# An LSTM step on one core: i and g change places, and f's sum takes two elements

### What does this kernel compute?

```python
xW = jnp.einsum('ntd,dg->ntg', x, Wx) + b
c0 = jnp.zeros_like(h0)

def step(carry, xw_t):
    prev_h, prev_c = carry
    a = xw_t + prev_h @ Wh
    i = jax.nn.sigmoid(a[:, :Hdim])
    f = jax.nn.sigmoid(a[:, Hdim:2 * Hdim])
    o = jax.nn.sigmoid(a[:, 2 * Hdim:3 * Hdim])
    g = jnp.tanh(a[:, 3 * Hdim:])
    next_c = f * prev_c + i * g
    next_h = o * jnp.tanh(next_c)
    return ((next_h, next_c), next_h)
...
return x + hs
```

### What does the change do?

f no longer uses three columns (zero and low part, high part with input) but two: its scan takes 2 elements per unit, and all three parts of the input are put into the second one. i takes the place of g as the gate whose parts a scan adds, and g that of i, with all added in PSUM and its tanh third. The last of o's three puts moves behind the third gate's matmuls. tanh of o is written where the scan for h's low part reads it, and the addition of 1 moves into that scan, so that VectorE's operation of L491 goes. The input product is reorganised by blocks of `BLOCK = 1` groups of 16 steps, with the same shapes as before.

```diff
-                put_beside(f_ps, F, u_next, True)
-                pe.wait_ge(g_sum_done, t + 1)
-                put_beside(g_ps, G, u_next, True)
+                put(f_ps[:, :, 1], F, u_next, True)
+                pe.wait_ge(i_sum_done, t + 1)
+                put_beside(i_ps, I, u_next, True)
...
                 pe.wait_ge(cell_in_done, 2 * (t + 1))
-                put_one(i_ps, I, u_next, True)
+                put(g_ps[:, :, 0], G, u_next, True)
                 pe.wait_ge(tanh_o_done, t + 1)
-                put_one(o_ps, O, u_next, True)
-                pe.wait_ge(h_hi_done, 2 * (t + 1))
+                put(o_ps[:, :, 0], O, u_next, True, range(2))
+                pe.wait_ge(h_hi_done, t + 1)
                 low_weights(f_ps, F)
-                low_weights(g_ps, G)
-                high_part(i_ps, w_hi, I, last=1)
+                low_weights(i_ps, I)
+                high_part(g_ps, w_hi, G, last=1)
                 pe.wait_ge(h_lo_done, t + 1)
                 both_parts(f_ps, F).then_inc(f_done, 1)
-                both_parts(g_ps, G).then_inc(g_done, 1)
-                high_part(i_ps, w_hi, I, first=1)
-                high_part(i_ps, w_lo, I)
-                low_part(i_ps, I).then_inc(i_done, 1)
+                both_parts(i_ps, I).then_inc(i_done, 1)
+                high_part(g_ps, w_hi, G, first=1)
+                high_part(g_ps, w_lo, G)
+                low_part(g_ps, G).then_inc(g_done, 1)
+                put(o_ps[:, :, 0], O, u_next, False, range(2, X_PARTS))
                 high_part(o_ps, w_hi, O)
...
-                act.wait_ge(g_sum_done, t + 1)
-                act.activation(scan_plus[:, :, 0:2], g_sum.unsqueeze(2).to_broadcast([P, N, 2]), ACT.Tanh, scale=unscale_reg)\
-                   .then_inc(tanh_g_done, 1)
-                act.wait_ge(i_done, t + 1)
-                act.activation(scan_i, i_ps.rearrange("p m j b -> p (m j b)"), ACT.Tanh, scale=unscale_reg)\
-                   .then_inc(cell_in_done, 1)
+                act.wait_ge(i_sum_done, t + 1)
+                act.activation(scan_i, i_sum, ACT.Tanh, scale=unscale_reg).then_inc(tanh_i_done, 1)
+                act.wait_ge(g_done, t + 1)
+                act.activation(scan_plus[:, :, 0:2], g_ps.rearrange("p m j b -> p (m j b)")
+                               .unsqueeze(2).to_broadcast([P, N, 2]), ACT.Tanh, scale=unscale_reg).then_inc(cell_in_done, 1)
                 act.wait_ge(o_done, t + 1)
-                act.activation(tanh_o[:], o_ps[:, :, 0], ACT.Tanh, scale=unscale_reg)\
+                act.activation(tanh_o, o_ps.rearrange("p m j b -> p (m j b)"), ACT.Tanh, scale=unscale_reg)\
...
-                dve.tensor_tensor_scan(f_sums, sum_flat, f_cols, 0.0, ALU.mult, ALU.add).then_inc(f_sum_done, 1)
+                dve.tensor_tensor_scan(f_sums, flat(sum_f_by), f_cols, 0.0, ALU.mult, ALU.add).then_inc(f_sum_done, 1)
...
-            def open_o(t):
-                dve.wait_ge(tanh_o_done, t + 1)
-                dve.tensor_scalar(low_by[:, :, 2], o_tanh, 1.0, None, ALU.add).then_inc(h_hi_done, 1)
```

More of the change, by code:

```diff
@@ L19 @@
 AHEAD = 2
+BLOCK = 1
 LAG = 2
@@ L78, in lstm_residual @@
         h_all = sb("h_all", [P, 36], F16)
-        sum_by = sb("sum_by", [P, N, X_PARTS])
+        sum_f_by = sb("sum_f_by", [P, N, 2])
+        sum_i_by = sb("sum_i_by", [P, N, 3])
         h_ring = sb("h_ring", [P, U, M, B])
-        tanh_o = sb("tanh_o", [P, M, B])
         c_half = sb("c_half", [P, N])
@@ L95, in lstm_residual, with flat @@
         xw_ps = bank("xw_ps")
[L98 to L104, removed]
+        def flat(columns):
+            return columns[:].rearrange("p n e -> p (n e)")
+        f_cols, i_cols = f_bank[:, 0:N * 2], i_bank[:, 0:N * 3]
+        f_ps, i_ps = (a.rearrange("p (m b s) -> p m s b", m=M, b=B) for a in (f_cols, i_cols))
+        g_ps, o_ps = (a[:, 0:M * B].rearrange("p (m j b) -> p m j b", m=M, j=1) for a in (g_bank, o_bank))
+        f_sums = f_sum_bank[:, 0:N * 2]
+        f_sum = f_sums[:, 1::2]
+        tanh_f = f_sum_bank[:, N * 2:N * 3]
         scan_out = c_bank[:, 0:N * 3]
         cell = c_bank[:, 2:N * 3:3]
-        tanh_c = tanh_c_bank[:, 0:N]
-        g_sums = tanh_c_bank[:, N:N * (1 + X_PARTS)]
-        g_sum = g_sums[:, 2::X_PARTS]
         scan_by = c_bank[:, N * 3:N * 6]
         scan_i = scan_by[:, 1::3]
+        tanh_c = tanh_c_bank[:, 0:N]
+        i_sums = tanh_c_bank[:, N:N * 4]
+        i_sum = i_sums[:, 2::3]
+        tanh_o = low_by[:, :, 1]
+        blocks = [(r, min(r + BLOCK, R)) for r in range(AHEAD, R, BLOCK)]
+        chunks_ps = xw_ps[:, 0:C * AHEAD * UB].rearrange("p (c n) -> p c n", c=C)
         h_low_out = h_all[:, 0:N * 4]
         h_minus = h_all[:, 19:19 + N * 4]
+        h_high_out = h_minus[:, 2::4]
         h_parts = h_all[:].rearrange("p (s x) -> p s x", s=2)[:, :, 3:18:4].rearrange("p s (m b) -> p s m b", m=M)
@@ L146, in lstm_residual @@
         f_sum_done = sem("f_sum_done")
-        g_sum_done = sem("g_sum_done")
+        i_sum_done = sem("i_sum_done")
         tanh_f_done = sem("tanh_f_done")
-        tanh_g_done = sem("tanh_g_done")
+        tanh_i_done = sem("tanh_i_done")
         cell_in_done = sem("cell_in_done")
@@ L205, in put_beside, with put @@
                 return pe.matmul(ps[:, :, 2], ident[:], x[:, :, 2], start=False, stop=not start, skip_group_check=True)
[L207 to L210, removed]
+            def put(ps, g, u, start, parts=range(X_PARTS)):
+                for part in parts:
+                    mm = pe.matmul(ps, ident[:], xw_sb[:, :, u // HALF, g, u % HALF, part],
+                                   start=(start and part == 0), stop=(not start and part == X_PARTS - 1), skip_group_check=True)
                 return mm
@@ L234, in low_part, with input_product, step @@
                     for m in range(M):
-                        mm = pe.matmul(ps[:, m, 0], w_last[:, k, [O, I].index(g), m * P:(m + 1) * P], h_parts[:, 0, k],
+                        mm = pe.matmul(ps[:, m, 0], w_last[:, k, [O, G].index(g), m * P:(m + 1) * P], h_parts[:, 0, k],
                                        start=False, stop=(k == M - 1), skip_group_check=True)
                 return mm
-            def input_product(chunk, k, ts, n):
+            def input_product(out, chunk, k, first, last):
                 m, g = divmod(chunk, 4)
-                return pe.matmul(xw_ps[:, chunk * n * B:(chunk + 1) * n * B], w_tile(wx_sb, m, g, k),
-                                 x_sb[:, ts, k, :], start=(k == 0), stop=(k == KD - 1))
-            def step(r, u, inputs):
+                return pe.matmul(out, w_tile(wx_sb, m, g, k), x_sb[:, LAG + first * U:LAG + last * U, k, :],
+                                 start=(k == 0), stop=(k == KD - 1))
+            def step(r, u):
                 t = r * U + u
@@ L250, in step @@
                 pe.wait_ge(f_sum_done, t + 1)
-                put_beside(f_ps, F, u_next, True)
-                pe.wait_ge(g_sum_done, t + 1)
-                put_beside(g_ps, G, u_next, True)
-                if inputs:
-                    chunk, k = divmod(u, KD)
+                put(f_ps[:, :, 1], F, u_next, True)
+                pe.wait_ge(i_sum_done, t + 1)
+                put_beside(i_ps, I, u_next, True)
+                j, n = divmod(t, BLOCK * U)
+                if n < C * KD and blocks[j:]:
+                    chunk, k = divmod(n, KD)
                     if t == 0:
@@ L259, in step @@
                     elif k == 0:
-                        pe.wait_ge(xw_read, C * r + chunk)
-                    mm = input_product(chunk, k, slice((r + AHEAD) * U + LAG, (r + AHEAD + 1) * U + LAG), U)
+                        pe.wait_ge(xw_read, C * j + chunk)
+                    mm = input_product(chunks_ps[:, chunk, 0:BLOCK * UB], chunk, k, *blocks[j])
                     if k == KD - 1:
@@ L285, in _ @@
                 for k in range(KD):
-                    mm = input_product(chunk, k, slice(LAG, LAG + AHEAD * U), AHEAD * U)
+                    mm = input_product(chunks_ps[:, chunk], chunk, k, 0, AHEAD)
             mm.then_inc(xw_done, 1)
@@ L291, in _ @@
             pe.wait_ge(wh_halved, 1)
-            for g, ps in ((F, f_ps[:, :, 1]), (G, g_ps[:, :, 1]), (I, i_ps[:, :, 0]), (O, o_ps[:, :, 0])):
+            for g, ps in ((F, f_ps[:, :, 1]), (I, i_ps[:, :, 1]), (G, g_ps[:, :, 0]), (O, o_ps[:, :, 0])):
                 for m in range(M):
@@ L298, in _ @@
             pe.wait_ge(cleared, 6)
-            for ps in (f_ps, g_ps):
+            for ps in (f_ps, i_ps):
                 pe.matmul(ps[:, :, 0], ident[:], h_parts[:, 0], start=False, stop=False, skip_group_check=True)
             pe.wait_ge(xw_cut, 1)
[L303 to L306, removed]
+            put(f_ps[:, :, 1], F, 0, False).then_inc(f_done, 1)
+            put_beside(i_ps, I, 0, False).then_inc(i_done, 1)
+            put(g_ps[:, :, 0], G, 0, False).then_inc(g_done, 1)
+            put(o_ps[:, :, 0], O, 0, False).then_inc(o_done, 1)
             pe.wait_ge(w_lo_done, 1)
```

(64 more changed lines are left out.)

### What did one profiled run look like?

One profiled execution on the slowest core, in us unless ns is written; L12 is line 12 of the kernel. 1 busy time (PEld: TensorE's weight loads), 2 busy tenths in 40 slices (PEclk: granted clock), 3 DMA queues, 4 the chain that ended last, 5 costly groups with the idle time before them and its releaser, 6 DMA issues.

```text
span 1863.7 us, 123078 instructions
## 1 busy us (share of the span) xinstructions
PE 1848.1 (99%) x53210; PEld 1842.8 (99%) x53210; DVE 1329.0 (71%) x9825; ACT 920.8 (49%) x6645; POOL 5.8 (0%) x8
## 2 busy tenths in 40 slices
PE   8999999999999999999999999999999999999998
PEld 8999999999999999999999999999999999999997
DVE  5777777777777777777777777777777777777776
ACT  3445444555555554455454555444554445544543
POOL 1000000000000000000000000000000000000000
DMA  2000000000000000000000000000000000000000
GB/s 93 4 5 4 4 4 5 4 4 5 4 4 4 4 4 5 4 4 4 4 26 5 4 4 4 4 4 4 5 4 15 5 4 4 4 4 4 5 14 6
DMA packets 2241, 14.17 MB, mean 8 GB/s; under 512 B 416, under 2 KB 672, under 8 KB 1568
## 3 DMA queue, kind: packets, MB, share of 16 engines
q1 hardware_dynamic: 1696, 6.30, 0.9%
HBM read 4.20 MB, written 2.10 MB: 3 GB/s over the span
## 4 chain that ended last, share of the span: by engine, by line
PE 98%; DVE 1%; issue 0%; DMA 0%; ACT 0%; POOLq 0%; SPq 0%; POOL 0%; DVEq 0%
PE xw_ps L241 25%; PE o_ps L229 12%; PE i_ps L229 12%; PE f_ps L216 7%; PE f_ps L222 6%; PE g_ps L222 6%; PE g_ps L216 6%; PE o_ps L235 6%; PE i_ps L235 6%; PE o_ps L209 4%; PE i_ps L209 3%; PE f_ps L204 2%; PE g_ps L204 2%; PE g_ps L205 1%; PE f_ps L205 1%
## 5 line engine op out<-in xcount | busy, mean ns | idle before, releaser
L241 PE MATMUL xw_ps<-x_sb,wx_sb 128*128 128x32 f32 (+1 forms) x2016 | 616.5, 401 | 6.9 <-DVE wx_sb L366 6.9
L241 PEld LDWEIGHTS xw_ps<-x_sb,wx_sb 128*128 128x128 f32 x2016 | 505.9, 312 | 6.9 <-DVE wx_sb L366 6.9
L331 ACT ACTIVATE f_sum_ps<-f_sum_ps 128x4 f32<-128x4 f32 x1024 | 161.8, 158 | 668.6 <-DVE f_sum_ps L469 668.6
L229 PE MATMUL i_ps<-h_all,w_hi 128*128 128x2 f16 x4092 | 393.0, 165 | 0.0
L209 PEld LDWEIGHTS i_ps<-xw_sb,ident 128*128 128x128 bf16 x3072 | 372.9, 174 | 0.0
L469 DVE TENSOR_TENSOR_SCAN f_sum_ps<-sum_by,f_ps 128x12 f32<-128x12 f32 x1024 | 191.8, 187 | 242.2 <-PE f_ps L222 206.3
L229 PEld LDWEIGHTS i_ps<-h_all,w_hi 128*128 128x128 f16 x4092 | 266.2, 104 | 0.0
L491 DVE TENSOR_SCALAR low_by<-tanh_o 128x4 f32<-128x4 f32 x1024 | 176.4, 172 | 125.7
L216 PE MATMUL f_ps<-h_all,w_lo 128*128 128x2 f16 x4092 | 263.0, 169 | 1.9
L478 DVE SCALAR_TENSOR_TENSOR scan_plus<-f_sum_ps,c_half 128x4 f32<-128x4 f32 x1024 | 168.5, 165 | 121.6 <-ACT f_sum_ps L331 0.2
L222 PE MATMUL g_ps<-h_all,w_hi 128*128 128x4 f16 x4092 | 253.4, 168 | 0.0
(11 more groups left out here) (82 smaller groups left out, 4908.9 us busy)
## 6 DMA issues: line engine op xcount, KB each, us to landing
x_sb<-x_p SPq DMA_DIRECT2D x1, 1984.0 KB, 10.3
wx_sb<-w_x SPq DMA_DIRECT2D x1, 1024.0 KB, 5.2
wh_sb<-w_h SPq DMA_DIRECT2D x1, 1024.0 KB, 7.0
out_p<-out_sb SPq DMA_DIRECT2D x1, 1020.0 KB, 4.1
out_p<-out_sb SPq DMA_DIRECT2D x1, 512.0 KB, 2.9
out_p<-out_sb SPq DMA_DIRECT2D x1, 448.0 KB, 2.7
out_p<-out_sb SPq DMA_DIRECT2D x1, 68.0 KB, 1.6
x_sb<-x_p SPq DMA_DIRECT2D x1, 64.0 KB, 4.9
```

The lines of the kernel that those rows point to most:

```text
L229: pe.matmul(ps[:, m, 0], w_tile(w, m, g, k), h_parts[:, 1, k], start=False, stop=False, skip_group_check=True)
L241: return pe.matmul(xw_ps[:, chunk * n * B:(chunk + 1) * n * B], w_tile(wx_sb, m, g, k), x_sb[:, ts, k, :], start=(k == 0), stop=(k == KD - 1))
L331: act.activation(tanh_f, f_sum, ACT.Tanh, scale=unscale_reg).then_inc(tanh_f_done, 1)
```

### How fast was the old version?

| | before |
|---|---|
| time, median of 3 runs | 1863.44 us |
| the profiled execution's own time | 1865.5 us |
| its span in the profile | 1863.7 us |
| granted clock, share of full | 1.0 |
| PE (matmul) busy | 1848.1 us, 99% |
| PEld (weight load) busy | 1842.8 us, 99% |
| DVE (VectorE) busy | 1329.0 us, 71% |
| ACT (ScalarE) busy | 920.8 us, 49% |

### What happened to the run time?

Slower: a run takes 1.0% more time than it did.

The changed kernel takes 1882.64 us (median of 5 runs, 1881.94 to 1883.04) against 1863.44 us (median of 5, 1862.8 to 1863.85): the ratio is 1.0103, 95% interval 1.0088 to 1.0118. It is slower by 19.2 us. The profiled executions lie 17.5 us apart (spans 1881.2 and 1863.7 us), because that of the kernel before was 2 us above its median and that of the changed kernel 0.4 us.

A forecast was written before the change was run, and what follows sets the result against it. The prediction took chain and TensorE's queue as level at 1.80 us a turn. One more matmul of 26.5 ns, less at most 10 ns of gap, over 992 steps adds 17 to 26 us, taken as 22.5: 1886 us, range 1873 to 1892.

The forecast's parts named there:

- one more matmul per step in TensorE's queue: TensorE's queue, steps with input product: f's puts become three matmuls instead of two, 26.5 ns more in 992 steps.
- the two are level: Loop turn: the chain from f's sum to h's high part and TensorE's queue both close it at 1.80 us.
- At most 10 ns of it disappear in the gap of the queue: TensorE idles at most 0.01 us around o's loads, so the added matmul costs 17 to 27 ns per step.
- the sum of 22.5 us: Whole loop: the value taken for the added matmul's net cost, from a span of 17 to 26 us.
- The prediction's strongest rival: TensorE's queue has 25 ns slack per step, so only the chain's 4 ns counts: 1859 us; faster was given 0.07.
- The chain gets shorter by some 4 ns: Chain, f's scan: 8 instead of 12 elements, estimated from 191 ns for 16 elements against 187 for 12.
- the third tanh may take that back: Third gate's tanh: writes 8 elements, 178 ns in place of 171, so its branch may take back the 4 ns.
- i and g change places, o's third put moves, VectorE's addition goes: Gates and VectorE: g and i trade two puts for three, o's put only moves, the high part already follows the cell's tanh.

### Why was the prediction right, and which term it mis-sized?

The forecast was slower, 1886 us, by one more matmul per step in TensorE's queue; measured were 1882.64 us.

*One turn of the loop is closed by a chain (f's sum and tanh, the cell, h's high part and the matmuls on it) and by TensorE's queue, and the two are level.* Right. The chain was the longer one by a little: with one matmul per step left out of the kernel before, its time was unchanged (ratio 1.000, 0.999 to 1.001). With one matmul added whose result nobody reads, it rose to 1.0071 of the kernel before, and with two to 1.0216.

*One matmul more per step costs 26.5 ns.* Right. From one added matmul to two, the mean step with input product went from 1.8133 to 1.840 us, 26.7 ns, and neighbouring weight loads of the changed kernel start 26.4 to 27.4 ns apart on average, except right behind the float32 matmul. The Trainium skill's page "TensorE: Matmul & The Clock Gate", section "Back-to-back issue gap", gives about 60 cycles, 25 ns, as the least spacing of isolated matmuls with 1 to 64 columns, and says that such a figure is too low for small matmuls that each load their own weights. The traces, with a weight load for every matmul and 2 to 8 columns, come nearly down to it, with 26.7 ns.

*At most 10 ns of it disappear in the gap of the queue.* This is the term that was mis-sized: the sum of 22.5 us took some 4 ns for the gap, and it was about 10 ns in the profiled execution. From the kernel before to the changed one, the time from the last of o's weight loads to the thirteenth load behind it fell from 356.6 to 346.7 ns on average, and the step with input product grew by 16.7 ns, 10.0 less than the 26.7 of a matmul. Rows rounded to 0.01 us could not show the size of such a gap; the mean of that distance over hundreds of steps could. Nor is its size fixed. The changed kernel's step less one matmul, 1.8133 less 0.0267, puts the earlier queue at 1.787 us, an estimate. The chain of the kernel before took 1.797 us in the profiled execution, and 1.800 us in later kernels with the same f, which leaves 13 ns. So one matmul more per step cost 19.2 us in the change, and 13.1 us where only a spare matmul was added later (1882.48 against 1869.42 us); the second figure lies under the 17 to 26 us that the sum allowed. The prediction's strongest rival, 25 ns of room in TensorE's queue so that only the shorter chain counts, falls.

*The chain gets shorter by some 4 ns, and the third tanh may take that back.* Right in its mechanism; that the net came out at 3.9 ns is luck. f's scan lost 8 ns (187 to 179), twice the estimate: that compared the scan of 12 elements in PSUM with one of 16 in SBUF, and the difference of 4 ns mixed the length with the place. The page "DVE: opcode table, instruction layouts, handler registers and perf-mode slots" of the Trainium skill, section "Datapath and trigger behaviour", says that the built-in scan runs at half throughput. The traces agree: 2 ns for each of the four elements saved, where another VectorE operation, without a scan, took roughly 0.9 ns an element (160 ns for 4 elements, 215 for 64, not all operands in the same memory). Of the 8 ns the last steps, where TensorE waits, kept 3.9 (1.7973 to 1.7933 us). The third tanh took back a part, as the prediction feared. The scan that makes the new cell waits for the carry (f's share of the old cell) and for the third tanh. In the kernel before, it started 34 ns behind the end of the carry and 38 behind that of the tanh, on average over the last steps; in the changed kernel it started 39 ns behind the carry and 33 behind the tanh, so that the tanh now ends last and holds that scan back by some 5 ns. With f's part alone, where the third tanh takes 169 ns, the tanh ends last too (33 ns against 37).

*i and g change places, o's third put moves, VectorE's addition goes: none of that counts.* Right. With f put back as it was and all of this kept, the kernel took 1.0002 of the time before (0.9992 to 1.0011), though VectorE had 100 us less to do.

The main cause, then: f's sum of two elements needs three puts instead of two. That is one matmul more in a queue that had room for about 10 ns of its 26.7. f's part alone on the kernel before gives the step of the whole change, 1.8133 us; the changed kernel without f's third put takes 1862.61 us, 0.9961 of the kernel before, which took 1869.71 us beside it. The 8 ns saved on the chain were worth 7 us there, where no matmul was paid for them. Against the 1863.44 us that the kernel before took beside the result, it would be under 1 us; those two times were not measured beside each other.

### What carries over to other kernels?

Where a chain and an engine's queue close the same loop within a few nanoseconds, shortening one pays only as long as nothing is added to the other. In this kernel a matmul of 2 to 8 columns cost its place in the queue, 26.7 ns, and one more of them outweighed a scan shorter by four elements, 8 ns. One matmul less, by itself, was worth nothing (ratio 1.000), because the chain then held the step. The room in a queue is read from the distance between neighbouring weight loads, as a mean over hundreds of steps; the busy share of 99% did not show it. The cheapest test of such a balance is an instruction whose result nobody reads, added once and twice, and one left out.

### What did the runs show of the hardware that was not expected?

The mean steps of the changed kernel and of the six experiments take few values: 1.7933, 1.800, 1.8133 and 1.840 us, which are 269, 270, 272 and 276 times 6.667 ns, each to within 0.2 ns. Three kernels with different work (the change, f's part alone, one spare matmul) have the same 1.8133 us to the fourth digit. Only the profiled kernel before lies between, at 1.7966 us, and its trace shows why: it alternates between two of these values. Of its 991 steps with input product, 487 take 1.798 to 1.801 us (mean 1.7998) and 504 take 1.790 to 1.797 us (mean 1.7935). With one matmul less, all 991 steps take about 1.800 us. If the share of the longer steps differs from one execution to the next, the 6 us between two sets of measurements of the kernel before are explained: 1024 steps at 6.7 ns are 6.8 us. That is an estimate; of the longer set of this kernel no trace was kept. What sets the raster, and what makes the kernel before change from one value to the other, wasn't tried. The raster would also explain why f's scan, 8 ns shorter, gave 6.7 ns a step in the kernels measured later (1.800 to 1.7933 us).
